# Edge loop of a two-layer graph network: VectorE splits the scaled h and builds the one-hot before it empties the sum banks

### Which function is being tuned?

```python
e = _mlp(mesh2grid_efeat, emb_W0, emb_b0, emb_W1, emb_b1, emb_g, emb_b)
e_in = jnp.concatenate([e, mesh_nfeat[src], grid_nfeat[dst]], axis=-1)
e_new = _mlp(e_in, edge_W0, edge_b0, edge_W1, edge_b1, edge_g, edge_beta) + e
agg = jax.ops.segment_sum(e_new, dst, num_segments=grid_nfeat.shape[0])
n_in = jnp.concatenate([grid_nfeat, agg], axis=-1)
n_new = _mlp(n_in, node_W0, node_b0, node_W1, node_b1, node_g, node_beta) + grid_nfeat
# _mlp: silu(x @ W0 + b0) @ W1 + b1, then a layer norm with gain and shift
```

### What does the change do?

In DVE's step, `low_rh(n - 2)` (the low part of scaled h of tile n-2 and its one-hot) now stands in front of `leave(n - 3)` (the emptying of the sum banks after tile n-3, if that tile ended a bucket). Nothing is added or taken away; the steps behind the loop, for the last tiles, keep their order.

```diff
                 low_p(n + 1, (u + 1) % 4)
             if exists(n - 1):
                 low_ht(n - 1, (u - 1) % 4)
+            if exists(n - 2):
+                low_rh(n - 2, (u - 2) % 4)
             if exists(n - 3):
                 leave(n - 3)
-            if exists(n - 2):
-                low_rh(n - 2, (u - 2) % 4)
 
             dve.wait_ge(rp_hi_ok, n + 1)
             dve.scalar_tensor_tensor(out=rp_lo[u][:], in0=p[u % 2][:], scalar=dev[u][:, 0:1], in1=rp_hi[u][:].bitcast(F32),
```

### Where does the old version spend its time?

The page is one execution under the profiler, slowest core; times in us unless marked ns, Lnnn a source line. Parts: engine busy times, 40 slices in busy tenths (PEclk is TensorE's granted clock), DMA queues, the critical chain, the costliest instruction groups (busy, mean ns, idle before and its releaser), DMA issues. The chain is left out here.

```text
span 2430.6 us, 44679 instructions
## 1 busy us (share of the span) xinstructions
PE 2231.9 (92%) x13059; PEld 1897.0 (78%) x13060; DVE 1484.9 (61%) x3258; ACT 1212.6 (50%) x2255; POOL 1125.4 (46%) x1665
## 2 busy tenths in 40 slices
PE   2988599999986799999999999999999999999797
PEld 1435388777765698998888989898898989889676
DVE  7012299534462577666777677766777677766566
ACT  0121111324311666676666766676666767667421
POOL 4777700000000455555655556555565556555323
PEclk9999799999998899999999999999999999999899
DMA  6223100000022533322323233232233323323121
GB/s 192 79 51 85 20 0 0 35 5 35 29 89 98 153 65 65 60 60 60 61 62 66 61 60 65 60 65 60 60 65 60 65 60 65 65 57 64 27 90 43
DMA packets 76276, 149.66 MB, mean 62 GB/s; under 512 B 14689, under 2 KB 15789, under 8 KB 76219
## 3 DMA queue, kind: packets, MB, share of 16 engines
q0 software_dynamic: 44864, 93.18, 19.5%
q1 hardware_dynamic: 31243, 55.63, 7.0%
q10 hardware_dynamic: 112, 0.11, 0.0%
HBM read 129.12 MB, written 19.46 MB: 61 GB/s over the span
## 5 line engine op out<-in xcount | busy, mean ns | idle before, releaser
L1180 POOL DMA_INDIRECT c_from_src<-s_dst_table,c_at_nodes x176 | 297.7, 1691 | 31.8 <-issue 31.8
L1528 PE MATMUL c_edge_bank<-c_m_hi,c_pt_hi 128*128 128x512 f32 x704 | 294.5, 418 | 0.0
L1302 DVE CUSTOM_DVE_ANT_0 c_var_bank<-c_var_bank,c_p,k_floor 128x512 f32<-128x512 f32 x176 | 133.5, 759 | 243.8 <-PE c_var_bank L1473 243.8
L1529 PE MATMUL c_edge_bank<-c_m_lo,c_pt_hi 128*128 128x512 f32 x704 | 279.7, 397 | 0.0
L1530 PE MATMUL c_edge_bank<-c_m_hi,c_pt_lo 128*128 128x512 f32 x704 | 278.9, 396 | 0.0
L1174 POOL DMA_INDIRECT c_from_src<-s_mesh_table,c_at_nodes x176 | 204.8, 1164 | 152.1 <-POOL c_at_nodes L1170 142.8
L1186 POOL TENSOR_TENSOR c_dev<-c_var,k_half 128x1 f32<-128x1 f32 x176 | 97.9, 556 | 332.1 <-DVE c_var L1287 332.1
L1416 ACT ACTIVATE c_h<-c_from_src 128x512 f32<-128x512 f32 x176 | 111.3, 633 | 279.4 <-DVE c_from_src L1321 279.4
L321 POOL DMA_INDIRECT s_records<-a_stage_rec,a_stage_row x170 | 207.8, 1222 | 56.8 <-issue 48.8
L1471 PE MATMUL c_var_bank<-c_m_hi,c_pt_hi 128*128 128x384 f32 x704 | 226.3, 321 | 8.0 <-ACT c_var_bank L1390 5.5
L1471 PE MATMUL c_var_bank<-c_m_hi,c_ht_hi 128*128 128x384 f32 x704 | 220.7, 313 | 0.0
(11 more groups left out here) (315 smaller groups left out, 6009.4 us busy)
## 6 DMA issues: line engine op xcount, KB each, us to landing
k_w<-in_L_gnn_Ws_self_dram SPq DMA_DIRECT2D x3, 1024.0 KB, 10.0
k_w<-in_L_gnn_Ws_neigh_dram SPq DMA_DIRECT2D x3, 1024.0 KB, 13.0
c_from_src<-s_mesh_table,c_at_nodes POOLq DMA_INDIRECT x176, 3.5
c_from_src<-s_dst_table,c_at_nodes POOLq DMA_INDIRECT x176, 4.6
s_records<-a_stage_rec,a_stage_row POOLq DMA_INDIRECT x170, 2.6
a_mesh<-in_L_gnn_mesh_nfeat_dram SPq DMA_DIRECT2D x10, 250.0 KB
k_h<-in_x_dram SPq DMA_DIRECT2D x1, 2500.0 KB
s_mesh_table<-a_mesh_out SPq DMA_DIRECT2D x10, 250.0 KB
```

Source lines behind the costliest of these rows:

```text
L1180: pool.indirect_dma_start(from_src[u][:], None, scratch["dst_table"], bass.IndirectOffsetOnAxis(ap=at_nodes[u][:, 1:2], axis=0), compute_o ...
L1302: dve.tensor_tensor_reduce(var1_bank[:], var1_bank[:], p[u % 2][:], 1.0 / D, k["floor"][:, 0:1], ALU.mult, ALU.add, var[u][:, 0:1]).then_i ...
L1528: pe.matmul(edge_bank[:], left[0], m_hi[1][:, c, :], start=False, stop=False, skip_group_check=True)
L1529: pe.matmul(edge_bank[:], left[0], m_lo[1][:, c, :], start=False, stop=False, skip_group_check=True)
```

### What were the times without the change?

| | |
|---|---|
| time, median of 3 runs | 2432.24 us (2425.73 to 2435.61) |
| the profiled execution | 2432.3 us, span 2430.6 us |
| busy: PE, PEld | 92%, 78% |
| busy: DVE, ACT, POOL | 61%, 50%, 46% |
| mean granted TensorE clock | 0.968 |
| edge loop in the span | about 820 to 2304 us |

### What was predicted before the run?

TensorE was taken to bound the edge loop, idling mainly ahead of the sums at nine emptyings. 8 us of idle time plus 3 us of clock falls made 11 us off: 2421.5 us, range 2411 to 2432.

### Faster or slower?

About level: a run takes 0.3% less time than it did.

| | before | after |
|---|---|---|
| time, median | 2431.81 us (20 runs, 2425.73 to 2436.17) | 2424.66 us (20 runs, 2421.08 to 2427.88) |
| ratio | 1 | 0.997 (95% interval 0.9964 to 0.9977) |
| span of the profiled execution | 2430.6 us | 2423.3 us |
| busy: PE, DVE | 2231.9, 1484.9 us | 2226.4, 1487.3 us |
| mean granted TensorE clock | 0.968 | 0.972 |

What follows compares the result with a forecast made beforehand.

Steps and rivals of the forecast that it cites:

- The reading of the releaser: First emptying: the 1.19 us before TensorE's sums are bucket-number load and wake-up; the named low part of scaled p is later.
- First mis-sized term: TensorE's sums at an emptying start near 970.7 us, 0.85 us earlier; over 9 places 8 us.
- Second term: Behind the emptyings' idle stretches, shorter gaps spare 2 to 3 falls of the granted clock at 1.3 us: 3 us.
- The way to the other side: In 167 other steps the bucket-end test's 0.24 us comes bare: 40 us added, 8 off, 2464 us; unlikely, slower 0.07.

Runs made afterwards that it cites:

- the longer emptying: The changed kernel with one more 128x512 memset into an unread spare tile in each emptying, ahead of the last clearing: 2436.66 us; in another execution 2438.26 us.

### Why was the prediction right in its direction and mechanism, and 4 us too large?

**The main cause.** TensorE loads the bucket number of a tile into a register behind its wait for the one-hot and ahead of its wait for the cleared banks. In the old order the one-hot was the last thing DVE made, behind the emptying, so at each of nine bucket ends the load lay bare: in the first one TensorE started 1.19 us after the one-hot's end, 0.65 us of it the load itself. In the new order the load runs under the emptying, and the sums start 0.06 us after the last clearing. TensorE's idle time in nine places fell from 17.1 to 12.1 us, and the time from 2431.81 to 2424.66 us. With DVE's order as it was and only the load moved ahead of the waits, the kernel took 2418.76 us and started the sums 0.11 us after the one-hot; with that early load on top of the change, it took 2423.55 us with 12.9 us of idle time. The load pays in one order and not in the other, which shows that covering it is what the change did.

**The reading of the releaser was right.** The trace named the low part of scaled p as what ended the wait. The prediction set that aside, because by the code that value belongs to a later tile. With the early load the sums began at 968.33 us, while that instruction ran from 968.14 to 968.89.

**First mis-sized term: 8 us of idle time, measured 5.0.** The prediction took 0.85 us from one emptying and multiplied by nine. Two things were wrong with it.

- It let the emptying end about where DVE's work had ended before, 0.1 us later. In fact DVE's stretch from the start of the low part of the turned h to its last needed result grew from 4.33 us (966.04 to 970.37) to 4.82 us (965.75 to 970.57): 0.17 us waiting for ScalarE's high part, which the emptying used to cover, and 0.40 us instead of 0.24 us of issue at the test are most of it. TensorE's wake-up, put at 0.2 us, was 0.06. The gain there was 0.64 us.
- The nine places are not alike. The bucket number's load took 0.60 to 0.86 us in six of them and 0.30 or 0.31 us in three. Those three idled only 1.63 to 1.71 us before and gained 0.3 us each. These are two loads of the kernel before, in the first emptying's and the third's stretch:

```profile
L1497 PEldq TENSOR_LOAD <-k_tile_bucket x1: 649/649/649, 970.6 to 970.6; - x1
...
L1497 PEldq TENSOR_LOAD <-k_tile_bucket x1: 302/302/302, 1259.4 to 1259.4; - x1
```

The Trainium skill, page "DMA: Bandwidth & Descriptors", section "Latency and other measured facts", gives a floor of about 600 ns for `tensor_load`. Most of these loads, TENSOR_LOAD in the rows, took about 300 ns (median 302 ns of 176), so the measurement decides.

**Second term: the clock, put at 3 us, measured 4.3 us in the pair of traces.** The prediction expected shorter idle stretches to spare two to three falls of the granted clock at 1.3 us, a price that it took from no row. Three fell away between the two traces, at 1.4 us. How many there are differs from execution to execution: the same kernel before, profiled again, had six and an edge loop 4.4 us longer, with the same 17.1 us of idle time. Of the timed 7.15 us this part is therefore an average that two traces can't fix. Net of 5.0 us of idle time and 2.1 us given back it would be 4.2 us, an estimate from the profile and the medians.

**A term that was left out: 2.1 us given back.** The emptying pushes the rest of DVE's step back, and since it ends later in the step than before, the low part of scaled p behind it starts later too: 4.73 to 4.94 us after the start of the low part of the turned h, against 4.24 to 4.46 us, in all nine places. TensorE meanwhile comes sooner. Seven steps behind an emptying took 0.1 to 0.6 us more. In the three longest of them the trace names ScalarE as what TensorE waited for (0.28, 0.35 and 0.27 us); in the other four no wait shows, and the delay starts at the matmul of the row below, which by the code waits for ScalarE. That ScalarE was late because of DVE is argued from these times, not tested. One of the three in the changed kernel, where the step was 0.55 us longer than before:

```profile
1419.32 0.51 PE L1464 MATMUL c_feat_bank<-c_w,c_attr_t 128*128 128x512 f32 x1 [0.27 <-ACT c_pt_f L1371]
```

So 8 and 3 us were forecast, 11 in all, and 5.0 and 4.3 less 2.1 came, 7.2 in the traces. The timed median of 2424.66 us lies in the forecast range of 2411 to 2432 us, 3 us above the point of 2421.5.

**The way to the other side did not come about.** It priced the test for a bucket's end, now between the one-hot and the low part of scaled p, at up to 40 us. The ordinary steps of TensorE are the same in both traces to 0.05 us but for the seven named and the loop's last two. DVE's wait for TensorE's product, over all 176 steps, was 243.8 us before and 229.2 us after: the test had room.

**What the change did more than it had to.** It moved two instructions. With only the one-hot in front of the emptying, and TensorE waiting for the parts of scaled h at the matmuls that read them, the kernel took 2417.26 us and idled 0.19 to 0.34 us at an emptying instead of 1.32 to 1.41. In the edge loop that is 4.5 us less than the change, not the full 10.1 us of idle time, as TensorE then waited for ScalarE in the steps behind (5.0 us in all, against 1.3). The timed medians differ by 7.4 us; in the trace, the fastest of four executions, 4.0 us lie ahead of and behind the loop, where the edit does nothing. The low part of scaled h, 0.75 us, had been moved onto the path to the cleared banks without need.

### What carries over to other kernels?

A register load that stands between two waits of an engine is only free while the second wait ends later than the load. Put loads of numbers that are known beforehand ahead of all waits; here that alone gave 13 us (11.7 in the edge loop of the traces), and moving the producers around gave 7. When an engine waits for several results, order the producer's work by what the waiting engine needs first, and wait for each operand at the instruction that reads it. And price a reordering at more than one of the places where it acts: the first one read here was twice as good as three of the others.

### What did the runs show of the hardware?

- An unchanged kernel, with idle stretches equal to 0.1 us in total, showed three falls of TensorE's granted clock to 0.50 in one execution and six in another, and the longer emptying showed two and six; the second execution of each was on another chip. A fall cost 1.4 to 1.5 us in the edge loop. It came behind 17 of 30 idle stretches of 1.94 to 2.20 us, and behind none of the 42 of 1.71 us and shorter. The Trainium skill, page "TensorE: Matmul & The Clock Gate", section "Part 1: The HAM clock gate", names two levels, 1.2 and 2.4 GHz; the traces agree, with 0.50 and 1.00.
- The same load of one number from SBUF to a register of TensorE took 0.30 us in most places and 0.60 to 0.86 us in six of the nine idle stretches before. Those six stood at times when a gather's transfers were landing (DMA share 0.94 to 1.15), but so did the three of 0.30 and 0.31 us (0.81, 0.90 and 1.06). So busy transfers alone do not tell them apart, and the cause stays open.
- A wait for several semaphores was put down in the trace to an instruction that had nothing to do with it (the low part of scaled p, of a later tile). It had ended at 971.03, and the matmul started at 971.56: a gap like this one says that something else stood between, and the rows of the engine's own queue showed it.
